# A pairwise bilinear tower: plain fp32 matmuls on two halves of the array, a ring of field pairs, and sums by adding transposes

**Trace summary.** The page is one execution under the profiler, slowest core; times in us unless marked ns, Lnnn a source line. Parts: engine busy times, 40 slices in busy tenths (PEclk is TensorE's granted clock), DMA queues, the critical chain, the costliest instruction groups (busy, mean ns, idle before and its releaser), DMA issues.

```text
span 326.6 us, 6274 instructions
## 1 busy us (share of the span) xinstructions
PE 294.0 (90%) x1776; PEld 230.2 (70%) x1776; DVE 234.5 (72%) x423; ACT 236.1 (72%) x1531; POOL 232.9 (71%) x309
## 2 busy tenths in 40 slices
PE   0467719999899999999999999999999999999996
PEld 0234705759778777789777788778878767887984
DVE  1242128779899985987786768877987777789991
ACT  5544414569999885959598766688886968578992
POOL 5877747238689888687499858588586877568980
PEclk9999955999999999999999999999999999999999
DMA  7878526741973541000010000100010100000000
GB/s 247 240 182 237 152 51 169 205 121 26 249 210 79 165 129 20 19 17 15 8 22 17 16 19 13 20 13 18 12 21 14 21 10 1 3 0 0 1 2 0
DMA packets 10584, 22.58 MB, mean 69 GB/s; under 512 B 3892, under 2 KB 4152, under 8 KB 10424
## 3 DMA queue, kind: packets, MB, share of 16 engines
q1 hardware_dynamic: 5440, 17.96, 19.5%
q0 software_dynamic: 4096, 4.20, 6.2%
q10 hardware_dynamic: 1016, 0.04, 0.2%
HBM read 14.06 MB, written 0.00 MB: 43 GB/s over the span
## 4 chain that ended last, share of the span: by engine, by line
PE 80%; issue 5%; ACT 4%; POOL 4%; DVE 3%; DMA 3%; DVEq 0%
PE ps_t L555 19%; PE ps_t L557 18%; PE ps_m L570 14%; PE ps_q L532 14%; PE ps_q L530 8%; POOL emb L302 4%; PE ps_m L586 3%; ACT prod L404 2%; DMA emb<-tbl,ids_sb 2%; DVE prod L464 2%; PE ps_m L592 2%; ACT ksplit L342 1%; DVE qlo L447 1%; DMA ids_sb<-ids 1%; ACT ksplit L341 1%
## 5 line engine op out<-in xcount | busy, mean ns | idle before, releaser
L464 DVE TENSOR_TENSOR prod<-ps_t,emb 128x1024 f32<-128x1024 f32 (+15 forms) x244 | 157.2, 690 | 52.2 <-PE ps_t L557 31.0
L404 ACT ACTIVATE prod<-prod 128x64 f32<-128x64 f32 x718 | 172.5, 245 | 28.1 <-DVE prod L464 16.9
L302 POOL DMA_INDIRECT emb<-tbl,ids_sb x128 | 127.4, 996 | 28.5 <-issue 23.7
L316 POOL TENSOR_TENSOR prod<-prod 128x320 f32<-128x320 f32 (+8 forms) x177 | 105.2, 601 | 56.1 <-DVE prod L464 50.1
L404 ACT ACTIVATION_READ_ACCUMULATOR prod<-prod 128x1 f32 x718 | 136.6, 190 | 0.0
L555 PE MATMUL ps_t<-ksplit,qhi 128*128 128x512 f32 (+7 forms) x360 | 124.4, 361 | 5.2 <-issue 3.0
L557 PE MATMUL ps_t<-ksplit,qlo 128*128 128x512 f32 (+7 forms) x360 | 115.3, 344 | 0.0
L555 PEld LDWEIGHTS ps_t<-ksplit,qhi 128*128 128x128 f32 x360 | 70.4, 196 | 17.8 <-issue 10.9
L557 PEld LDWEIGHTS ps_t<-ksplit,qlo 128*128 128x128 f32 x360 | 70.8, 197 | 4.9
L532 PE MATMUL ps_q<-ident,emb 128*64 128x128 f32 x256 | 59.7, 318 | 0.3 <-issue 0.3
L570 PE MATMUL ps_m<-prod,ident 128*128 128x80 f32 (+6 forms) x448 | 54.7, 274 | 5.5 <-issue 5.3
(11 more groups left out here) (45 smaller groups left out, 76.2 us busy)
## 6 DMA issues: line engine op xcount, KB each, us to landing
early<-k_raw SPq DMA_DIRECT2D x16, 496.0 KB
ksplit<-early SPq DMA_DIRECT2D x32, 248.0 KB
emb<-tbl,ids_sb POOLq DMA_INDIRECT x128
early<-w SPq DMA_DIRECT2D x1, 1024.0 KB
early<-w SPq DMA_DIRECT2D x1, 512.0 KB
ids_sb<-ids SPq DMA_DIRECT2D x1, 64.0 KB, 1.9
ident<-identity SPq DMA_DIRECT2D x1, 64.0 KB, 2.1
z<-dense ACTq DMA_DIRECT2D x4, 8.0 KB
```

The lines of the kernel that those rows point to most:

```text
L302: pool.indirect_dma_start(emb[:, t % 2, f, :], None, tables[f], bass.IndirectOffsetOnAxis(ap=ids_sb[:, t, f:f + 1], axis=0),).then_inc(emb ...
L316: pool.tensor_tensor(v[:, :, 0:w], v[:, :, 0:w], v[:, :, w:2 * w], ALU.add).then_inc(gsum_step, 1)
L404: last = act.activation(src, src, ACT.Copy, accum_out=z[:, t % 2, col0[k] + c:col0[k] + c + 1])
L464: last = dve.tensor_tensor(prod[:, n % PRODS, o:o + w], ps_t[:, n % SLOTS, o:o + w], emb[:, t % 2, i0:i1, :].rearrange("p i e -> p (i e)") ...
```

**Old kernel.**

| | before |
|---|---|
| time, median of 3 runs (lowest, highest) | 332.87 us (328.2, 334.2) |
| the profiled execution: its time, its span | 328.4 us, 326.6 us |
| granted TensorE clock, mean share of full speed | 0.979 |
| TensorE busy (matmul) | 294.0 us, 90% of the span |
| VectorE busy | 234.5 us, 72% |
| ScalarE busy | 236.1 us, 72% |
| GpSimd busy, its halvings (L316, 177 instructions) | 232.9 us, 71%; 105.2 us |
| chain that ended last | TensorE 80%, issue 5%, ScalarE 4%, GpSimd 4% |
| slices of 8.2 us with TensorE at 0.9 busy or more | 32 of 40, the first of them at 49 us |

**Reference program.**

```python
e = jnp.stack([tbl_0[ids[:, 0]], ..., tbl_31[ids[:, 31]]], axis=1)      # (512, 32, 64)
ROW, COL = np.triu_indices(32, k=1)
z = jnp.einsum('bne,hne,bnh->bn', e[:, ROW], L0_rec_kernel, e[:, COL])  # kernel: (64, 496, 64)
h = jnp.concatenate([z, dense_ctx], axis=1)                              # (512, 512)
h = jnp.maximum(h @ W_top1 + b_top1, 0.0)                                # (512, 512)
h = jnp.maximum(h @ W_top2 + b_top2, 0.0)                                # (512, 256)
y = h @ W_top3                                                           # (512, 1)
```

**Modification.** The fields are owned in a ring: the 16 pieces of one round belong to the field pairs (0, 1), (2, 3) and so on, and each field meets the 8 that follow it; a second set of 16 pieces has the partners from 9 on (8 or 7 of them). The first 15 fields are copied behind the last, so that partners are always consecutive. Two fields that stand side by side are turned by one 128x128 transpose; the even one lands on partitions 0 to 63, the odd one on 64 to 127, and the matrices for the two lie on the same halves. A piece is two plain fp32 matmuls of 64 rows, one on each half, into two banks. Nothing is split into high and low parts, and the matrices are loaded straight to their place. The products of 12 of a tile's 32 pieces (`.` in `REDUCER`) are written by VectorE with the 64 elements of a pair 192 columns apart, and TensorE sums them with 64 transposes that add up in PSUM, twice a tile (8 pieces, then 4). In the other pieces ScalarE sums 5 to 8 of the 14 or 16 pairs (`SHARE`), and VectorE or GpSimd the rest. The functions `split_chunk`, `high_q`, `low_q`, `move_chunk`, `sum_piece` of TensorE and `finish_sum` are gone; the dense layers of the last tile run as those of the others.

```diff
...
+NEAR_FIRST = [0, 1, 2, 3, 4, 16, 5, 17, 6, 18, 7, 19, 8, 20, 9, 21, 10, 22, 11, 23,
+              24, 25, 12, 26, 27, 13, 28, 29, 14, 30, 31, 15]
+STACK_FIRST = [0, 1, 12, 16, 2, 3, 13, 17, 4, 18, 14, 5, 19, 6, 15, 20, 7, 21, 8, 22,
+               9, 23, 10, 11, 24, 25, 26, 27, 28, 29, 30, 31]
+ORDER = [NEAR_FIRST, NEAR_FIRST, NEAR_FIRST, STACK_FIRST]
+STACK_A = [1, 3, 16, 17, 18, 19, 20, 21]
+STACK_B = [12, 13, 14, 15]
+ROW_B = [0, 2, 4, 5]
+ROW_C = [6, 7, 8, 9, 10, 22, 11, 23]
+ROW_D = [24, 25, 26, 27, 28, 29, 30, 31]
+REDUCER = [
+    "V.V.V.V.V.V.V.V.VGVGVG.GV.GV.GV.",
+    "G.V.G.V.G.V.G.V.GVGVGV.GV.GV.GV.",
+    "G.V.G.V.G.V.G.V.GVGVGV.GV.GV.GV.",
+    "G...V...G..V.G..V.GVGVGVGVVVVVVV",
+SHARE = [
+    "80808080808080808888770770770770",
+    "80808080808080808888770770770770",
+    "80808080808080808888770770770770",
+    "80008000800808008088888877777655",
...
+def owner(piece):
+    return 2 * (piece % 16)
+def first_partner(piece):
+    return 1 if piece < 16 else 9
+def partners(piece):
+    return 8 if piece < 24 else 7
...
+    def side_steps(t, k):
+        steps = []
+        if t == 0:
+            steps += {3: [("turn", 0, 1)], 9: [("turn", 0, 2)], 18: [("turn", 0, 3)]}.get(k, [])
+        else:
+            steps += {4: [("turn", t, 2)], 12: [("turn", t, 3)]}.get(k, []) if t < LAST else {12: [("turn", t, 2)]}.get(k, [])
+            steps += {0: [("stack_b", t - 1, 0)], 2: [("stack_b", t - 1, 1)], 6: [("rows", t - 1, 0)],
+                      8: [("tower", t - 1, 0)], 10: [("tower", t - 1, 1)], 14: [("tower", t - 1, 2)],
+                      16: [("tower", t - 1, 3)]}.get(k, []) if t < LAST else {}.get(k, [])
+            if t == LAST:
+                steps += {0: [("stack_b", t - 1, 0)], 1: [("stack_b", t - 1, 1)], 5: [("rows", t - 1, 0)],
+                          6: [("tower", t - 1, 0)], 8: [("tower", t - 1, 1)], 10: [("tower", t - 1, 2)],
+                          11: [("tower", t - 1, 3)]}.get(k, [])
+        if t < LAST:
+            steps += {18: [("stack_a", t, 0)], 20: [("stack_a", t, 1)], 22: [("stack_a", t, 2)],
+                      24: [("stack_a", t, 3)]}.get(k, [])
+            steps += {26: [("turn", t + 1, 0)], 28: [("turn", t + 1, 1)]}.get(k, [])
+            if t + 1 == LAST:
+                steps += {30: [("turn", t + 1, 3)]}.get(k, [])
+        else:
+            steps += {19: [("stack_a", t, 0)], 20: [("stack_a", t, 1)], 22: [("stack_a", t, 2)],
+                      23: [("stack_a", t, 3)], 25: [("stack_b", t, 0)], 26: [("stack_b", t, 1)]}.get(k, [])
+        return steps
...
-        ksplit = sb("ksplit", [P, KCOLS], FP32R)
-        kraw = early[:, 0:RAWS * HW].rearrange("p (s n) -> p s n", s=RAWS)
+        k_sb = sb("k_sb", [P, KC])
+        emb = sb("emb", [P, 2, FIELDS + WRAP, EMB])
+        qt = sb("qt", [P, 2, FIELDS // 2 * P])
+        stack = sb("stack", [P, EMB, 16 * len(stack_slot)])
+        ring = sb("ring", [P, RING, 2 * BANK])
...
+            def load_kernel(c):
+                lo = kcol[NEAR_FIRST[CHUNK * c]]
+                hi = kcol[NEAR_FIRST[CHUNK * (c + 1)]] if c + 1 < NCHUNK else KC
+                sp.dma_start(k_sb[:, lo:hi], k_in[:, lo:hi]).then_inc(k_here[c], 16)
+            def wrap(t):
+                for g in range(-(-WRAP // GROUP)):
+                    wait_emb(sp, t, g)
+                if t >= 2:
+                    sp.wait_ge(mult_done, (t - 1) * NP)
+                sp.dma_start(emb[:, t % 2, FIELDS:, :], emb[:, t % 2, 0:WRAP, :]).then_inc(wrap_here[t % 2], 16)
+            sp.dma_start(ids_sb[:], ids).then_inc(ids_here, 16)
+            sp.dma_start(ident[:], ident_in).then_inc(ident_here, 16)
+            for c in range(NCHUNK):
+                load_kernel(c)
+            sp.dma_start(dense_sb[:], dense).then_inc(dense_here, 16)
+            wrap(0)
+            sp.dma_start(w1_sb[:], w1).then_inc(weights_here, 16)
+            sp.dma_start(w2_sb[:], w2).then_inc(weights_here, 16)
+            sp.dma_start(w3_sb[:], w3).then_inc(weights_here, 16)
+            sp.dma_start(b1_sb[:], b1).then_inc(weights_here, 16)
+            sp.dma_start(b2_sb[:], b2).then_inc(weights_here, 16)
...
+            def read_turn(t, g):
+                n = q_place["turn", t, g]
+                act.wait_ge(q_full, n + 1)
+                act.activation(qt[:, t % 2, g * BANK:(g + 1) * BANK], ps_q[:], ACT.Copy).then_inc(q_free, 1)
+            def read_stack_a(t):
+                act.wait_ge(z_full, z_place["stack_a", t, STACK_A_STEPS - 1] + 1)
+                act.activation(zt[:, 0, :], ps_z[:, 0:P], ACT.Copy).then_inc(z_free, 1)
+            def read_stack_b(t):
+                act.wait_ge(z_full, z_place["stack_b", t, STACK_B_STEPS - 1] + 1)
+                act.activation(zt[0:64, 1, :], ps_z[0:64, 0:P], ACT.Copy).then_inc(z_free, 1)
...
+                prod = prod_of(t, k)
+                for c in range(rest(t, k), pairs(t, k)):
+                    src = prod[:, c * EMB:(c + 1) * EMB]
+                    col = zcol[ORDER[t][k]] + c
+                    last = act.activation(src, src, ACT.Copy, accum_out=z[:, t % 2, col:col + 1])
...
+                windows = emb[:, t % 2, owner(piece) + first_partner(piece), :]
+                bilinear = ps_t[:, n % SLOTS, :].rearrange("p (o c) -> p o c", o=2)[:, :, 0:w]
+                if stacked(t, k):
+                    col = 16 * stack_slot[piece]
+                    dve.tensor_tensor(
+                        stack[:, :, col:col + 16].rearrange("p e (o n) -> p o n e", o=2),
+                        bilinear.rearrange("p o (n e) -> p o n e", e=EMB),
+                        bass.AP(windows.tensor, windows.offset, [windows.ap[0], [EMB, 2], [EMB, w // EMB], [1, EMB]]),
+                        ALU.mult).then_inc(mult_done, 1)
+                else:
+                    dve.tensor_tensor(
+                        prod_of(t, k)[:, 0:2 * w].rearrange("p (o c) -> p o c", o=2), bilinear,
+                        bass.AP(windows.tensor, windows.offset, [windows.ap[0], [EMB, 2], [1, w]]),
+                        ALU.mult).then_inc(mult_done, 1)
...
-            def turn(n):
-                t, g = divmod(n, NGROUP)
-                wait_emb(pe, t, g)
-                if n >= 1:
-                    pe.wait_ge(qlo_done, n)
-                for f in range(GROUP):
-                    rows = emb[:, t % 2, GROUP * g + f, :]
-                    pe.transpose(ps_q[0:EMB, f * P:(f + 1) * P], rows, ident[:])
-                    last = pe.matmul(ps_q[EMB:P, f * P:(f + 1) * P], rows, ident[:], start=True, stop=True)
-                last.then_inc(turned, 1)
+            def turn(t, g):
+                for half in range(2):
+                    wait_emb(pe, t, 2 * g + half)
+                pe.wait_ge(q_free, q_place["turn", t, g])
+                for s in range(BLOCK // 2):
+                    two = emb[:, t % 2, BLOCK * g + 2 * s:BLOCK * g + 2 * s + 2, :].rearrange("p f e -> p (f e)")
+                    last = pe.transpose(ps_q[:, s * P:(s + 1) * P], two, ident[:])
+                last.then_inc(q_full, 1)
             def bilinear(t, k):
                 n = t * NP + k
-                pe.wait_ge(qlo_done, t * NGROUP + pieces[k][-1][0] // GROUP + 1)
+                piece = ORDER[t][k]
+                s = piece % 16
+                pe.wait_ge(q_free, q_place["turn", t, s // 4] + 1)
                 if t == 0:
-                    for c in range(chunk_of[k - 1] + 1 if k else 0, chunk_of[k] + 1):
-                        pe.wait_ge(lo_moved[c % RAWS], 32 * (c // RAWS + 1))
+                    pe.wait_ge(k_here[chunk_of[piece]], 16)
                 if n >= SLOTS:
                     pe.wait_ge(mult_done, n - SLOTS + 1)
-                o = 0
-                for j, i0, i1 in pieces[k]:
-                    q = (t * NGROUP + j // GROUP) % QS
-                    f = j % GROUP
-                    i = i0
-                    while i < i1:
-                        w = min((i1 - i) * EMB, BANK - o % BANK)
-                        src = pair_column(i, j) * EMB
-                        dst = ps_t[:, n % SLOTS, o:o + w]
-                        pe.matmul(dst, qhi[:, q, f * P:(f + 1) * P], ksplit[:, src:src + w],
-                                  start=True, stop=False)
-                        last = pe.matmul(dst, qlo[:, q, f * P:(f + 1) * P], ksplit[:, src:src + w],
-                                         start=False, stop=True)
-                        o += w
-                        i += w // EMB
+                w = partners(piece) * EMB
+                for half in range(2):
+                    on = slice(64 * half, 64 * half + 64)
+                    last = pe.matmul(ps_t[:, n % SLOTS, half * BANK:half * BANK + w], qt[on, t % 2, s * P:(s + 1) * P],
+                                     k_sb[on, kcol[piece]:kcol[piece] + w], start=True, stop=True)
                 last.then_inc(pairs_done, 1)
...
+            def stack_sums(t, which, part):
```

(159 more changed lines are left out.)

463 lines of the change are left out of this document (120 added, 343 removed).

**Forecast.** TensorE was taken to bound the kernel before; after, four balanced engines would need 43 to 49 us a tile. Start 17 + four tiles of 50 + end 9 = 226 us, range 211 to 254.

**Outcome.** The kernel now needs 1.3% more time.

The changed kernel takes 333.23 us (median of 10 runs, 332.01 to 336.6), the kernel before 332.03 us in the same comparison (10 runs). The ratio is 1.013, with a 95% interval of 1.007 to 1.019; it is taken over the undisturbed runs alone, so it is not quite the ratio of the medians. A forecast of 226 us, and of a gain, was wrong: TensorE has 60 us less to do, and the kernel is no faster.

A forecast was written before the change was run, and what follows sets the result against it.

The forecast's parts named there:

- to the first product: Start of the kernel: eight to twelve gathers must land before the first product, about 17 us.
- fixed orders on balanced engines cost a few us a tile, 50 in all: Each of four tiles: four engines need 43 to 49 us, and fixed orders bring a tile to 50 us.
- the way in which the forecast allowed for a slower kernel: Piece matmuls: halves do not overlap and switches cost, 1.9 us a piece, kernel about 350 us; slower given 0.05.
- TensorE was under-sized: TensorE, whole kernel: pieces 106 us, adding transposes 53, turns 7, dense layers near 22, together 188 us.
- VectorE has 50 us a tile and not 47.5: VectorE, whole kernel: 128 products about 152 us, 47 sums 31, 33 final sums 7, together 190 us.
- GpSimd was divided wrongly: GpSimd: gathers 127 us and halving 33 pieces 59, together 186 us, nearly all in the first three tiles.
- The end: After the fourth tile: the last sums and dense layers take 9 us.
- ScalarE's 603 sums: ScalarE: 603 pairs summed in place of 718, at 0.24 us each, 145 us; 170 with reads and dense layers.

**Why the prediction was wrong.**

**The main cause of the measured outcome.** TensorE got 60 us less to do (294 to 234 us busy), but its idle time grew by 65 us (33 to 97), so that the kernel took 333.2 us where the one before had taken 332.0. The largest single part of this lies in the first 75 us, in which TensorE is idle for 56.5 us and had been for 27.7. There, from 25 to 66 us, is a standstill: TensorE, VectorE and ScalarE were ready but learned of each other's results 9 to 27 us late, while GpSimd issued 47 gathers without doing anything else. The runs show that the unbroken row of gathers makes it. With a fill of a scratch tile between the gathers VectorE was busy 33.6 us from 24 to 66 us in place of 5.6, and the kernel took 321.9 us. With the row ended at 46 us and not at 61, it took 321.4 us. With the third tile's halvings taken from GpSimd, so that 35 gathers stood in one row there, a new standstill of 40 us arose and the kernel took 367.0 us. The kernel before had a milder one, with a row of 32 gathers and a wait of 10.9 us on VectorE, and the change, by putting GpSimd's first halving at the 18th piece in place of the third, lengthened the row to 47.

What the standstill costs is known only in part. Each of the two cures gave back 11 to 12 us (3.5 and 3% by the ratios), and the run with no standstill at all still took 76.6 us from its first product (26.5) to the second tile's (103.1), since there the others waited up to 14.7 us for GpSimd, whose gathers now came one each 1.65 us. So of the 107 us between the forecast and the measured time the runs put some 12 down to the row of gathers; the rest is in the steps below.

**Term by term.** The forecast was a sum over stretches; the measured ones are from the traces.

| stretch | forecast | measured |
|---|---|---|
| to the first product | 17 us | 22.4 us |
| first tile | 50 | 92.8 |
| second tile | 50 | 60.6 |
| third tile | 50 | 70.6 |
| fourth tile | 50 | 69.8 |
| after it | 9 | 15.6 |
| sum | 226 | 331.8 (the span) |

The first stretch is longer because the 12th gather, which the first product needs, had been issued by 17.7 us, but the product waited for its rows until 22.4 us.

**The step that failed** is "fixed orders on balanced engines cost a few us a tile, 50 in all": it took four engines' totals, 43 to 49 us a tile, for the time of a tile, the same for each. No tile came near 50. The first lies 43 us above it, by the standstill and by gathers that all come ahead of the first halving; the later ones lie 11 to 21 us above it, first of all because TensorE alone is busy for 57 to 60 us in each and not 47. The sign of this stood in the profile of before, where TensorE is busy only 0.7 and 0.1 of the fifth and sixth slice, and the forecast did not ask why.

**The halves of the array do overlap,** so that the way in which the forecast allowed for a slower kernel, 350 us because the halves work in turn, is not what happened. A piece is four instructions, two on each half, and where TensorE is not kept waiting a piece of 1,024 columns starts each 0.96 us. One instruction of 512 columns was put at 4 x 0.104 = 0.42 us from the pace of those with 128 columns, so four in a row would take about 1.66 us: by this estimate the overlap is worth a factor of 1.7. The Trainium skill, "TensorE: Matmul & The Clock Gate", Part 3 (packing small matmuls), says that matmuls on different row groups of the array run at the same time, and gives 3.07 times for four of 32 rows each; this trace, with two of 64 rows, agrees in kind.

**TensorE was under-sized,** at 188 us where it was busy for 234. A tile was put at 188/4 = 47 us; in the second tile it is busy 56.8: the pieces 32 us (forecast 27, for 0.83 us each), the transposes 16.9 (forecast 13). With every second of the adding transposes left out this tile took 54.1 us and not 60.6, and the kernel 316.7 us; so this is what sets its pace. VectorE has 50 us a tile and not 47.5, since a product whose elements are written 768 bytes apart lasts 1.93 us and not 1.22; written side by side they took 1.22, but the kernel took 329.6 us (0.1 to 0.9% less), for VectorE was not the last to be ready and TensorE's load became slower. The Trainium skill, "SBUF — State Buffer", in the part on the port swizzle, says that each access that crosses to a new 16-byte line pays a penalty; the strided write (1.93 us against 1.22) and the strided load of 128 columns (0.163 us a transpose against 0.122) agree with that in sign, the strided load of 64 columns (0.119 against 0.121) does not show it.

**GpSimd was divided wrongly.** The forecast had 186 us for it, "nearly all in the first three tiles", and still wrote 43 to 49 us a tile: 186/3 is 62. It is late in the third tile. The last gather for the fourth is issued at 238.3 us, and TensorE, whose order has the turn of those fields ahead of the third tile's last pieces, sits idle for 11.7 us until it has landed; no run took this wait away alone:

```profile
240.89 1.08 PE L459 MATMUL ps_q<-ident,emb 128*128 128x128 f32 x4 [11.69 <-DMA emb<-tbl,ids_sb]
```

**Where tiles meet,** TensorE's order puts transposes that need the tile's very last stacked product first, and its lead over VectorE is lost: it waits 1.8 us for that product, does 32 transposes in 5.3 us (at a granted clock of 0.50 from 115.3 to 118.7 us; the next 32 take 3.7), one pair of pieces, and 32 more, and VectorE waits 5.1 and 2.4 us for it:

```profile
115.01 5.32 PE L489 MATMUL ps_z<-ident,stack 128*64 128x128 f32 x32 [1.78 <-DVE stack L416]
```

The fourth tile has three such groups of 64 in place of two (192 transposes, 22.3 us) and takes 69.8 us; with every second transpose left out it took 62.5. That their place costs time as well is read from the trace; no run has moved them.

**The end** takes 6.6 us more than forecast: the last dense layers have no parts that start early any more, TensorE is idle for 5.1 us ahead of them, and they begin at half the clock (the granted clock is 0.50 from 318 to 321 us and 0.78 in the mean from 316.2 us on). No run tested this.

Right were the counts and the prices of what stays: ScalarE's 603 sums take 144.9 us (forecast 145), and the other products 1.23 us.

**What to carry to other kernels.**

Busy time taken off the fullest engine is worth only what its idle time does not take back: cut the trace at the stages' borders, and sum a forecast over stages, each with its own last wait, the first one above all. Where one engine issues many indirect DMAs, look for a stretch in which everything else stands still with nothing to wait for, and put other work between them; here an engine that had been off the critical path cost the kernel some 12 us through a row of gathers that nobody had paced, and more by coming late with them. And an operand layout that suits one engine is priced on both: the one that writes it and the one that reads it.

**What the runs showed of the hardware.**

- A row of GpSimd's indirect DMAs, 1.25 us apart with nothing between, delays other engines' semaphore updates (the end of a group of transposes at 27.7 us reached its reader at 54.98 us), and also instructions that wait for nothing (idle times of 0.95 and 1.39 us between the matmuls of one piece, which otherwise follow each other without a gap). It set in after about 17 gathers at the start, after some 13 in a second row behind a pause of 7.4 us, and after about 8 in the third tile; it ended 2 to 8 us behind the row. While it lasts in the first tile, updates come through about 11 us apart (VectorE's products at 33.3, 43.8 and, after ScalarE's read at 55.0, 66.3 us). With a fill of 0.54 us behind each of the 47 gathers, which are then 1.65 us apart, it does not arise, nor where halvings stand between the gathers of the second and third tile. What inside the chip is held up, and whether it is the spacing or the work between them that cures it, stays open.
- An adding transpose of 128x128 costs 0.122 us (31.4 us for 256) with its operand's columns side by side and 0.163 us with a stride of 256 bytes; with 64 columns the stride made no difference (31.1 and 30.5 us for 256).
